# Masking the row maxima of a causal attention on TensorE instead of VectorE

### What is the reference?

```python
h = x @ W1 + b1                                    # x normalised; q, k, v of each head
w = jnp.einsum('bhqd,bhkd->bhqk', q, k) / dk       # 4 batches, 16 heads, 1024 x 1024
mask = jnp.tril(jnp.ones((S, S), dtype=x.dtype))
w = jax.nn.softmax(w * mask - (1.0 - mask) * NEG_BIG, axis=-1)
a = jnp.einsum('bhqk,bhkd->bhqd', w, v)
```

### What does the change do?

The product of a diagonal chunk stays open (`stop=False`), and a second matmul adds the mask to its last 128 columns: a bfloat16 identity as weights, a 128 x 128 triangle of 0 and -4e6 as moving data. This is done for two heads at once, after the products of both; each mask matmul then announces its bank. VectorE takes a plain maximum of every chunk, the first chunk of the second half into `first_top` and the diagonal one into `tops`, and joins the two with one elementwise maximum per group. The shares of maxima between the other steps are rounded so that pairs of heads stay together.

```diff
-        self.later = sb("later", [P, BANK], BF16)
+        self.later = sb("later", [P, P], BF16)
+        self.identb = sb("identb", [P, P], BF16)
...
+    def diagonal(m):
+        return m[3] == (m[1] + 1) * P
...
-        ends = [round(len(products) * sum(sizes[:n]) / sum(sizes)) for n in range(len(sizes) + 1)]
+        ends = [2 * round(len(products) * sum(sizes[:n]) / sum(sizes) / 2) for n in range(len(sizes) + 1)]
...
-            cut = len(share) // 2
+            cut = len(share) // 4 * 2
...
                         k = A.fill(pe, step)
                         rows, _ = heads(h // 2)
-                        pe.matmul(bankA[:, k, 0:k1 - k0], sq[rows, g % NS, h % 2, qt * P:(qt + 1) * P],
-                                  sk[rows, g % NS, h % 2, k0:k1], start=True, stop=True).then_inc(A_filled, 1)
+                        last = pe.matmul(bankA[:, k, 0:k1 - k0], sq[rows, g % NS, h % 2, qt * P:(qt + 1) * P],
+                                         sk[rows, g % NS, h % 2, k0:k1], start=True, stop=not diagonal(a[1:]))
+                        if not diagonal(a[1:]):
+                            last.then_inc(A_filled, 1)
+                        elif h >= 2:
+                            for bank in (A.bank(("max", g, h - 2, qt, k0, k1)), k):
+                                pe.matmul(bankA[:, bank, k1 - k0 - P:k1 - k0], c.identb[:], c.later[:],
+                                          start=False, stop=True).then_inc(A_filled, 1)
                     elif kind == "top":
                         g, half = a
                         A.wait_emptied(pe, ("max", g) + (EARLY, LATE)[half][-1])
+                        if half:
+                            pe.wait_ge(merged, nth(g, b) + 1)
...
                         k = A.take(dve, step)
-                        before = first_top[:, h, qt % HT:qt % HT + 1]
-                        if k1 < (qt + 1) * P:
-                            ringA.emptied(dve.tensor_reduce(before, bankA[:, k, 0:n], AX.X, ALU.max))
-                        else:
-                            if k0:
-                                A.wait_emptied(dve, ("max", g, h, qt, 0, BANK))
-                            ringA.emptied(dve.tensor_tensor_reduce(bankA[:, k, 0:n], bankA[:, k, 0:n], c.later[:, BANK - n:BANK], 1.0,
-                                                                   before if k0 else -3e38, ALU.add, ALU.max,
-                                                                   tops[:, half, h, qt % HT:qt % HT + 1]))
+                        to = tops[:, half] if diagonal(a[1:]) else first_top[:]
+                        ringA.emptied(dve.tensor_reduce(to[:, h, qt % HT:qt % HT + 1], bankA[:, k, 0:n], AX.X, ALU.max))
+                        if half and a[1:] == LATE[-1]:
+                            A.wait_emptied(dve, step)
+                            dve.tensor_tensor(tops[:, half], tops[:, half], first_top[:], ALU.max).then_inc(merged, 1)
```

More of the change, by code:

```diff
@@ L404, in make_more_constants @@
                        pattern=[[1, P]], channel_multiplier=-1).then_inc(c.made, 1)
-    pool.affine_select(out=c.later[:], in_=c.later[:], compare_op=ALU.is_ge, fill=-4e6, base=BANK - P,
-                       pattern=[[-1, BANK]], channel_multiplier=1).then_inc(c.made, 1)
+    pool.affine_select(out=c.later[:], in_=c.later[:], compare_op=ALU.is_ge, fill=-4e6, base=0,
+                       pattern=[[-1, P]], channel_multiplier=1).then_inc(c.made, 1)
     pool.iota(c.slot_i[:], pattern=[[1, s.CAP]], base=1, channel_multiplier=0).then_inc(c.made, 1)
@@ L414, in convert_constants @@
     dve.wait_ge(c.converted, 1)
+    dve.tensor_copy(c.identb[:], c.ident[:]).then_inc(c.converted, 1)
     dve.tensor_copy(c.digit_f[:], c.digit_i[:, :, 0]).then_inc(c.converted, 1)
@@ L1158, in attention_block @@
         stacked = [sem(f"stacked{k}") for k in range(2)]
-        spilled, top_in = sem("spilled"), sem("top_in")
+        spilled, top_in, merged = sem("spilled"), sem("top_in"), sem("merged")
         masked, ex_used = (sem(n) for n in ("masked", "ex_used"))
```

### What did one profiled run look like?

One profiled execution on the slowest core, in us unless ns is written; L12 is line 12 of the kernel. 1 busy time (PEld: TensorE's weight loads), 2 busy tenths in 40 slices (PEclk: granted clock), 3 DMA queues, 4 the chain that ended last, 5 costly groups with the idle time before them and its releaser, 6 DMA issues. The chain is left out here.

```text
span 1934.3 us, 31576 instructions
## 1 busy us (share of the span) xinstructions
PE 1557.6 (81%) x10976; PEld 1126.6 (58%) x10976; DVE 1251.7 (65%) x3664; ACT 637.9 (33%) x1092; POOL 506.1 (26%) x457
## 2 busy tenths in 40 slices
PE   3349999999735787888978887888763499999997
PEld 2238999999733333454434433454333389999997
DVE  6667777776356575666756776677527677676763
ACT  2123333332111444443434444334441133333331
POOL 2024444444330021001211121011110244445443
PEclk9569999999965788886778888889685699999999
DMA  5323443442224322213222332233101234443422
GB/s 191 119 69 83 89 88 88 88 88 45 28 66 93 98 56 55 55 45 105 50 54 55 98 101 55 55 68 89 20 23 69 69 83 89 89 88 86 90 45 28
DMA packets 84990, 142.87 MB, mean 74 GB/s; under 512 B 10816, under 2 KB 69056, under 8 KB 81728
## 3 DMA queue, kind: packets, MB, share of 16 engines
q1 hardware_dynamic: 60096, 106.72, 20.7%
q0 software_dynamic: 24768, 34.62, 10.9%
HBM read 94.64 MB, written 50.59 MB: 75 GB/s over the span
## 5 line engine op out<-in xcount | busy, mean ns | idle before, releaser
L1466 ACT ACTIVATE expo_a<-bankB_a 128x1024 f32<-128x1024 f32 (+3 forms) x384 | 301.8, 811 | 376.5 <-PE bankB_a L1400 374.1
L1383 PE MATMUL bankA_a<-sk_a,sq_a 63*128 63x512 f32 (+3 forms) x768 | 262.5, 494 | 125.2 <-DMA sk_a<-k_rows 73.6
L1383 PEld LDWEIGHTS bankA_a<-sk_a,sq_a 63*128 63x128 f32 x768 | 127.3, 226 | 317.5 <-DVE first_top_a L1531 104.4
L842 ACT ACTIVATE act_f<-up 128x512 f32<-128x512 f32 x256 | 152.9, 597 | 474.9 <-PE up L777 459.1
L795 PE MATMUL down<-w_hi,h_hi 128*128 128x256 f32 x1024 | 289.6, 283 | 2.8 <-DVE h_lo L906 2.8
L795 PE MATMUL down<-w_hi,h_lo 128*128 128x256 f32 x1024 | 290.3, 284 | 0.0
L795 PE MATMUL down<-w_lo,h_hi 128*128 128x256 f32 x1024 | 290.1, 283 | 0.0
L899 DVE CAST h_hi<-act_f 128x512 fp32r<-128x512 f32 x256 | 111.6, 436 | 221.9 <-ACT act_f L842 210.7
L1308 POOL TENSOR_SCALAR_AFFINE_SELECT expo_a<-expo_a 128x512 f32<-128x512 f32 x128 | 81.2, 636 | 621.9 <-ACT expo_a L1466 621.9
L1400 PE MATMUL bankB_a<-sq_a,sk_a 64*128 64x512 f32 (+3 forms) x768 | 213.3, 441 | 2.6 <-ACT expo_a L1466 2.6
L777 PE MATMUL up<-xs_hi,w_hi 128*128 128x512 f32 x512 | 209.1, 408 | 4.9 <-DVE xs_lo L867 4.8
(11 more groups left out here) (172 smaller groups left out, 2350.5 us busy)
## 6 DMA issues: line engine op xcount, KB each, us to landing
w_in<-in_L_ffn_w_dram SPq DMA_DIRECT2D x32, 1024.0 KB, 6.5
sq_a<-q_rows SPq DMA_DIRECT2D x32, 256.0 KB, 5.3
sk_a<-k_rows SPq DMA_DIRECT2D x32, 256.0 KB, 6.8
table<-row_n SPq DMA_DIRECT2D x4, 1056.0 KB, 8.2
table<-row_a SPq DMA_DIRECT2D x4, 1056.0 KB, 5.3
xin<-in_L_attn_x_dram SPq DMA_DIRECT2D x4, 1024.0 KB, 9.6
xin_a<-x SPq DMA_DIRECT2D x4, 1024.0 KB, 7.5
q_rows<-qk_hi_a SPq DMA_DIRECT2D x16, 256.0 KB
```

The lines of the kernel that those rows point to most:

```text
L842: up_ring.emptied(act.activation(act_f[:, j % 2, :], up[:, j % 2, :], ACT.Gelu))
L1383: pe.matmul(bankA[:, k, 0:k1 - k0], sq[rows, g % NS, h % 2, qt * P:(qt + 1) * P], sk[rows, g % NS, h % 2, k0:k1], start=True, stop=True).t ...
L1466: ringB.emptied(act.activation(ex[:, i % NX, p:G:2, 0:HALF - cols(i)], bankB[:, p, :, 0:HALF - cols(i)], ACT.Exp, scale=SCALE))
```

### How long did it take before?

| | before |
|---|---|
| time, median of 3 runs | 1924.27 us (1917.77 to 1943.0) |
| the profiled execution's own time | 1936.0 us |
| its span | 1934.3 us |
| granted TensorE clock, mean | 0.851 |
| TensorE matmul busy | 1557.6 us (81%) |
| VectorE busy | 1251.7 us (65%) |
| ScalarE busy | 637.9 us (33%) |
| plain maxima (line 1531) | 256, 684 ns each |
| masked maxima, first chunk only / second chunk (line 1535) | 256, 520 ns / 256, 553 ns |

### Did it help?

Slower: a run takes 2.5% more time than it did.

| | before | after |
|---|---|---|
| median | 1924.08 us (1917.77 to 1943.0, 4 runs) | 1973.83 us (1971.26 to 1982.34, 4 runs) |
| the profiled execution's own time, span | 1936.0, 1934.3 us | 1971.26, 1969.5 us |
| granted TensorE clock, mean | 0.851 | 0.854 |

The changed kernel takes 1.025 times as long (95% interval 1.0172 to 1.0327), which is 49.75 us between the medians (a quotient of 1.026; the ratio with its interval is taken over all runs). The two profiled executions lie only 35 us apart, since that of before is one of its longer ones; so the traces serve for where the time went and the timed runs for how much.

The account below looks back on a forecast made before the run. TensorE was taken as the engine that has the work. Masks 40 us plus pairing 5 us minus VectorE's gain 5 us, less 8 us for gaps, gave +32 us on 1924: 1956 us, between 1915 and 1998.

Parts of the forecast that it names:

- TensorE is what has the work, and work added there is mostly paid for: In three long stretches TensorE is busy 181.23, 199.08, 197.35 of 240 us; added work mostly costs time, VectorE savings mostly don't.
- 512 masks at about 0.10 us each, four fifths exposed: 40 us, less 8 us for gaps that take some of them up: In the attention, 512 extra TensorE matmuls with weight loads take 50 us, 40 us exposed; gaps take up 8 us.
- The pairing holds banks back: 5 us: In the three-bank ring, banks reach VectorE only after both products and both masks; TensorE waits longer, adding 5 us.
- VectorE gains 5 us: Plain instead of masked maxima save 10 to 20 us, less 16 joins, only where TensorE waits: 5 us gained.
- The way to the other side: the masks fill gaps and raise the clock: In the attention, masks filling gaps raise the granted clock from 0.78 to 0.83; some 40 us return, about 1915 us.

### Why the prediction held in its range, and which of its terms did not

The forecast was 1956 us (1915 to 1998), slower; 1973.83 us was measured. The direction and the engine were right. That the kernel is slower is clear of noise; that it is slower by over 2% is not (1.0172 to 1.0327), and the chances, 0.48 for within 2% and 0.45 for slower by more, leave both open. But the sum came near by luck: the masks and the pairing cost some 49 us more than the 37 us that were put down for them, and what the change gains was 33 us more than the 5 us put down.

**The main cause.** The added masks and the way in which they are paired cost TensorE and the bank ring more than VectorE saves. Taking both out of the changed kernel gives 0.981 of the time before instead of 1.025. Of the whole, +49 us come from the 512 mask matmuls and +37 us from announcing two of three banks together, against 38 us gained. The ledger, each line the difference of two ratios times 1924 us:

| part of the change | from ratio to ratio | us |
|---|---|---|
| shares rounded, pairs stay together | 1 to 0.9882 | -23 |
| plain maxima and join instead of masked maxima | 0.9882 to 0.9806 | -15 |
| both banks of a pair announced together | 0.9806 to 0.9996 | +37 |
| 512 masks of 64 rows | 0.9996 to 1.0085 | +17 |
| the other 64 rows of each mask | 1.0085 to 1.025 | +32 |
| sum | | +48 |

The first and the third line each compare kernels timed together; the others compare kernels timed at different times, and on different chips where both are recorded, by their ratios to the kernel before. The intervals of the second line overlap (0.9802 to 0.9963, 0.9757 to 0.9855), so that gain is likely and not shown. Those of the third (0.9855 and 0.9967), the fourth (1.0025 and 1.0047) and the last (1.0123 and 1.0172) do not touch.

**TensorE is what has the work, and work added there is mostly paid for.** It held. In the long attention stretch (640 to 1360 us) TensorE's busy time went from 585.02 to 617.13 of 720 us, VectorE's fell from 477.61 to 446.30, and VectorE's idle time ahead of its maxima grew from 174 to 234 us over the whole kernel.

**512 masks at about 0.10 us each, four fifths exposed: 40 us, less 8 us for gaps that take some of them up.** The masks measured +49 us against these 32, and the mechanism was not the one given. I had priced each mask by its own columns and load. Masks of the same columns that use only half the rows cost 17 us, so that part was priced too high. The other 32 us come from the rows. The two products of a pair use different halves of the array and run side by side (two of 512 columns in 0.49 us, as long as one). Masks of half the rows, one in each half, run side by side as well, and the scores start 0.04 us after them. Masks of all 128 rows begin 0.42 us after the pair, in place of 0.34 us, and keep the scores back for another 0.21 us. From pair to scores it is 0.64 us, against 0.38 us with half-array masks and 0.33 us without any.

This delay goes with the step from half the array to the whole, and does not need the bfloat16 type: float32 weights of 128 rows behind such a pair also begin 0.43 us after it, with 0.24 us of idle weight path. The Trainium skill, "TensorEngine Tiling (Array Packing)", Key Properties, says that changing the tiling mode, not just the tile, drains TensorE; the traces agree, with 0.24 us of idle weight path ahead of the full-array load. The Trainium skill, "TensorE: Matmul & The Clock Gate", The mechanism, says that a weight load overlaps running matmuls only when its row group differs; the traces here differ, and they decide. With pairing and no masks, the scores' weights for both halves load 0.11 us behind a pair that runs in both halves, and a load of 128 rows begins 0.11 us behind a product of 128 rows.

Placed singly behind each product, the same 512 masks made the kernel 2066.88 us (1.0695 of before). Each then also stands between two products that ran together: the second starts 0.59 us after the first. The granted clock from 640 to 1360 us was 0.76 there, against 0.83 with neither masks nor pairing (0.81 to 0.83 in all the kernels but the two with masks behind each product), and what each of the two costs is not separated. Unpaired the masks cost (1.0695 - 0.9806) x 1924 = 171 us, against 49 + 37 = 86. So the pairing, which costs 37 us by itself, saves more than it costs once the masks are full-array.

**The pairing holds banks back: 5 us.** This step failed, by a factor of about seven. The mechanism was named and then given a token. With the pairing and no masks at all the kernel lost 37 us against the one without pairing. With three banks and two taken at once, the engines take turns: in the first group TensorE waits 0.47 us for a bank, then VectorE 0.35 us for the pair.

**VectorE gains 5 us.** Too small, as far as the runs tell: likely 15 us, not resolved. Within it the 16 joins were put at 0.1 us each; they took 1085 ns in the mean, 17.4 us of VectorE's time in all.

**Left out of the sum: the rounding of the shares.** I read it as bookkeeping. In the kernel before, other steps stood between the two products of 6 pairs in each group. Rounding alone made the kernel faster by 1.2% as a ratio over all runs (interval 0.9802 to 0.9963), by 1.0% between the medians (1908.59 against 1928.45 us). That keeping pairs adjacent lets them run side by side is argued from the pair's 0.49 us and from matmul busy time that fell by 13.5 us; the number of bank waits changes with it too, and I did not separate the two.

**The way to the other side: the masks fill gaps and raise the clock.** It did not come. The granted clock from 640 to 1360 us is 0.82 before and after. With a mask behind each product of the kernel before, TensorE was busy for 647.70 of these 720 us in place of 585.02, and its granted clock was 0.78, not higher. Nor had the trace of the kernel before given ground for it: in the 5 us at a granted clock of 0.50 TensorE was busy for all 5.

Left open: whether a fourth bank in the ring would give back the 37 us; not tried.

### What carries over to other kernels?

Price an instruction on TensorE by its rows and its neighbours, not by its columns alone: where small products share the array, one full-array matmul between two of them made the second start 0.59 us after the first in place of beside it, though the mask itself is recorded as 0.23 us long. Before announcing several buffers together, count the buffers: two of three held until both are done turns an overlap into a turn-taking. And when a change bundles a schedule edit with a new operation, time the schedule edit alone; here it was the part with a measured gain (1.2%), without the masks or the new maxima.

### What did the runs show of the hardware that I had not expected?

- Two products of 63 rows and 512 columns in different halves of the array take 0.49 us together at full clock, the same as one alone (0.49 us).
- Behind such a pair of 512 columns a weight load of 128 rows waits 0.42 us (bfloat16) or 0.43 us (float32), with 0.24 us of idle weight path. Float32 loads of 64 rows, for both halves, begin 0.11 us behind the pair while it still runs, and a load of 128 rows begins 0.11 us behind a product of 128 rows.
- A bfloat16 load of 64 rows began 0.34 us behind the pair; why it was not at 0.11 us like the float32 ones is open.
- The join of two 128x16 tiles on VectorE took 176 ns at best, 477 in the median and 2993 at most, 1085 ns in the mean of 16. Its cause wasn't looked for; the kernel that kept it and lost masks and pairing was 1.9% faster than before.
